# An unrolled program with a new step order in a fused graph-attention and transformer kernel

**Profile.** One profiled execution on the slowest core, in us unless ns is written; L12 is line 12 of the kernel. 1 busy time (PEld: TensorE's weight loads), 2 busy tenths in 40 slices (PEclk: granted clock), 3 DMA queues, 4 the chain that ended last, 5 costly groups with the idle time before them and its releaser, 6 DMA issues.

```text
span 653.9 us, 10746 instructions
## 1 busy us (share of the span) xinstructions
PE 533.7 (82%) x3780; PEld 449.7 (69%) x3780; DVE 401.3 (61%) x752; ACT 222.7 (34%) x421; POOL 223.6 (34%) x185
## 2 busy tenths in 40 slices
PE   2868837889798979897989799879989697768667
PEld 0757725669686878686868786778778685666457
DVE  5576837467666776775867576767666653544112
ACT  2232110544144324523263416340634153203320
POOL 1161460146321643155215620462245321421012
PEclk9965855799799989997999999998999898879759
DMA  6631070304220241016020702070206210330000
GB/s 207 220 120 47 2 160 1 94 2 115 48 76 5 82 80 56 23 54 107 2 76 0 160 2 76 0 160 0 78 0 132 28 34 2 95 66 19 1 1 17
DMA packets 36169, 40.00 MB, mean 61 GB/s; under 512 B 3328, under 2 KB 32552, under 8 KB 35888
## 3 DMA queue, kind: packets, MB, share of 16 engines
q1 hardware_dynamic: 36144, 39.66, 24.0%
HBM read 28.87 MB, written 10.52 MB: 60 GB/s over the span
## 4 chain that ended last, share of the span: by engine, by line
PE 45%; DVE 19%; DMA 14%; issue 8%; SPq 5%; POOL 4%; ACT 4%; DVEq 0%; POOLq 0%; ACTq 0%
PE ps L1167 16%; DMA kst<-qk_d 9%; PE ps L1413 7%; PE ps L1429 5%; PE ps L1388 5%; DVE nm L1010 5%; DMA qk_d<-ya 4%; SPq L328 3%; PE ps L1329 3%; PE ps L1317 2%; PE ps L1302 2%; POOL splz L411 2%; SPq L325 1%; DVE xr L961 1%; DVE msk L841 1%
## 5 line engine op out<-in xcount | busy, mean ns | idle before, releaser
L1010 DVE TENSOR_REDUCE nm<-ps 128x2 f32<-128x512 f32 x128 | 83.2, 688 | 42.4 <-PE ps L1388 42.2
L1167 PE MATMUL ps<-splz,wh 128*128 128x256 f32 x512 | 101.9, 297 | 7.7 <-POOL splz L411 6.4
L1388 PE MATMUL ps<-kst,qst 96*128 96x256 f32 x256 | 62.5, 354 | 42.9 <-DMA kst<-qk_d 37.7
L1167 PEld LDWEIGHTS ps<-splz,wh 128*128 128x128 f32 x512 | 84.4, 202 | 9.7 <-issue 7.0
L411 POOL TENSOR_TENSOR hs<-g,hs 128x512 fp32r<-128x512 f32 x32 | 41.0, 1280 | 125.1 <-DVE hs L742 125.1
L638 ACT ACTIVATE ya<-ps 128x512 f32<-128x512 f32 x128 | 69.5, 595 | 40.4 <-PE ps L1413 38.9
L1388 PEld LDWEIGHTS ps<-kst,qst 96*128 96x128 f32 x256 | 46.1, 231 | 53.4 <-DMA kst<-qk_d 21.8
L1167 PE MATMUL ps<-splz,wl 128*128 128x256 f32 x256 | 75.0, 293 | 0.0
L675 ACT ACTIVATE g<-ps 128x512 f32<-128x512 f32 x32 | 19.1, 598 | 140.9 <-PE ps L1167 140.8
L1413 PE MATMUL ps<-qst,kst 100*128 100x256 f32 x256 | 54.6, 324 | 4.8 <-issue 1.7
L1167 PE MATMUL ps<-wh,hs 128*128 128x256 f32 x256 | 57.2, 300 | 1.0 <-POOL hs L411 1.0
(11 more groups left out here) (154 smaller groups left out, 1109.3 us busy)
## 6 DMA issues: line engine op xcount, KB each, us to landing
qk_d<-ya SPq DMA_DIRECT2D x16, 512.0 KB, 3.1
qst<-qk_d SPq DMA_DIRECT2D x24, 256.0 KB, 5.1
kst<-qk_d SPq DMA_DIRECT2D x48, 128.0 KB, 5.7
x_tok<-x SPq DMA_DIRECT2D x8, 256.0 KB, 3.9
x_add<-x SPq DMA_DIRECT2D x8, 256.0 KB, 3.8
result<-xr SPq DMA_DIRECT2D x8, 256.0 KB, 2.2
adjR<-adj SPq DMA_DIRECT2D x8, 220.0 KB, 3.2
adjC<-adj SPq DMA_DIRECT2D x8, 220.0 KB, 3.6
```

The lines of the kernel that those rows point to most:

```text
L1010: dve.tensor_reduce(nm[:, :, h], ps[:, h % 2].rearrange("p (c s) -> p c s", c=TC), AX.X, ALU.max, negate=True).then_inc(mx_ok.sem, 1)
L1167: ins = pe.matmul(dst, lhs(a, k), rhs(c, k), start=first_ and n == 0 and m == 0, stop=last_ and n == len(ks) - 1 and m == 2, **kw)
L1388: ins = pe.matmul(ps[:, bk, c * S:(c + 1) * S], qst[0:96, h // 2, c * P:(c + 1) * P], kst[0:96, h, :], start=True, stop=True)
```

**Old kernel.**

- median of 3 runs: 655.46 us (652.37 to 662.97)
- span of the profiled execution: 653.9 us
- instructions: 10746
- mean granted TensorE clock: 0.896 of 2.4 GHz
- transfers: 40.00 MB, mean 61 GB/s

**Task.**

```python
# layer 0: graph attention over the first 20 tokens, two directions
q_exp = jnp.where(row_zero[..., None], 0.0, q[:, None, :])      # row_zero: sum of a row of x is 0
self_feat = concatenate([x, q_exp]) @ W_self.T + b_self
for d in range(2):
    A = adj or its transpose, first 20 columns                   # 11 edge labels
    aff = where(A.sum(-1) > 0, qh @ kh / 4, NEG) + A @ w_bias + b_bias
    output += einsum(softmax(aff), self_feat[:, :20], Wout[d]) + bout
x = x + relu(output)
# layer 1: adaptive RMS norm, rotary attention with 16 heads of 16, gated MLP of 1024
scale, shift = split(silu(cond @ w1 + b1) @ w2 + b2)             # one pair for each norm
nx = rmsnorm(x) * weight * (1 + scale) + shift
x = x + attention(rope(nx @ wq + bq), rope(nx @ wk + bk), nx @ wv + bv) @ wo + bo
nx = second rmsnorm of x
x = x + (gelu(nx @ w_gate) * (nx @ w_up)) @ w_down
```

**Patch.** The program is written anew around the same arithmetic.

- **Unrolled.** The hardware loop goes; each engine's list names step and batch (`gate(0, 0)(2)`), 731 steps on TensorE.
- **New order.** q/k/v of a batch come ahead of the transposed scores of the batch before; the first layer runs up to three batches ahead of the scores; the MLP runs two batches behind q/k/v and is woven between scores and transposed scores.
- **Banks.** q/k/v use the MLP's banks 5, 6 and 7; `wo`, `oT`, `nz` join bank 2. `qk` waits for the MLP three batches back; `hidden` and `down` wait until q/k/v two batches ahead are read (`qkv_ahead`).
- **Stacks by halves.** Stores of q and k go apart, 18 loads per batch replace nine, and each half of the heads waits for its own half of the transposed scores before (`q_stack`, `k_stack`).
- **Condition outside TensorE.** The query product of all batches is formed once as a column; `nz_store` and `nz_load` spread the row flags over partitions through DRAM, GpSimd's `nzq` multiplies flags by the column and adds the bias, VectorE's `selfc` adds this to the product.
- **Layout on the host.** x also comes transposed, and the adjacency comes with both directions; `xT`, `nzTt` and `adjT` go.
- **Small products.** `k0` and `v0` become `small`, two times eight matmuls in four column groups, with one transpose (`kT`) and fewer VectorE passes (`kev`, `kb`, `vb`).
- **Moved between engines.** `xl` from VectorE to GpSimd; the MLP's high part (`hhigh`) and two of four `pTc` copies (`pTa`) from VectorE to ScalarE; `selfc` from ScalarE to VectorE; bias of layer 0 to ScalarE (`selfb`), its relu into `x1add`.
- **Residual ring.** Five tiles `res` hold x from the load to the store; x is loaded once, and the sums are made in place.

```diff
-            with eng.Fori(1 - lag, B - lead) as it:
-                round_(it)
...
-                "nx": 2, "qk": (0, 1), "v": 2, "qkT": (0, 1), "nmT": 2, "o": 2, "oT": (0, 1), "aT": 2,
-                "wo": 5, "nz": 6, "g": 5, "u": 6, "d": 7}
...
+                "nx": 7, "qk": (5, 6), "v": 7, "qkT": (5, 6), "nmT": 2, "o": 2, "oT": 2, "aT": 2,
+                "wo": 2, "nz": 2, "g": 5, "u": 6, "d": 7}
...
+        def qkv_ahead(b):
+
+            return min(b + BEHIND, B - 1)
...
+            def q_stack(part, at, half):
+                a, z = half * PAIRS // 2, (half + 1) * PAIRS // 2
+
+                def step(b):
+                    before(sp, st_ps, b - 1, 2 * z)
+                    sent = (hi_out, lo_out)[part][0]
+                    sp.wait_ge(sent.sem, sent.at(b))
+                    sp.dma_start(qst[at:at + 32, a:z, :].bitcast(FP32), qk_d[part, 32 * a:32 * z].rearrange("(q r) s -> r q s", r=32)
+                                 ).then_inc(stack_in[half].sem, 16)
+                return step
...
+            def nzq(b):
+
+                pool.wait_ge(nzb_in.sem, nzb_in.at(b))
...
+                for k in range(KC):
+                    ins = pool.tensor_scalar(self32[:, k, :].rearrange("p (c t) -> p c t", c=TC), nzb[:].rearrange("p (t c) -> p c t", c=TC), qc[:, k, b:b + 1], vec[:, V_BS + k:V_BS + k + 1], ALU.mult, ALU.add)
...
+            def hhigh(j):
+                def step(b):
+                    act.wait_ge(hm_ok.sem, hm_ok.at(b, j + 1))
...
+                    act.activation(hs[:, j % 2, 0], g32[:, j % 2], ACT.Copy).then_inc(hh_ok.sem, 1)
...
+            def selfc(b):
+                dve.wait_ge(nzq_ok.sem, nzq_ok.at(b))
+                dve.wait_ge(self_ps.sem, self_ps.at(b))
+                dve.tensor_tensor(self32[:], ps[:, BANK["self"]].rearrange("p (k s) -> p k s", k=KC), self32[:], ALU.add).then_inc(self_ok.sem, 1)
...
+            def small(which):
...
+                    for k in range(KC):
+                        for j in range(4):
+                            ins = pe.matmul(ps[MP * j:MP * (j + 1), bk, 0:P], self32[:, k, 0:MP], wsm[:, which, k, j, :],
+                                            start=k == 0, stop=k == KC - 1)
...
             def qk(c):
                 def step(b):
                     bk = BANK["qk"][c]
-                    if not first(b):
-                        pe.wait_ge(at_ok.sem, at_ok.at(b - 1, c + 1))
+                    before(pe, (gelu_ok, hm_ok)[c], b - 1 - BEHIND)
+                    before(pe, qk_ok, b - 1, c + 1)
...
+                        before(pe, ex_ok, b - 1, H - 1 + h)
...
-                    if h == 0:
-                        pe.wait_ge(stack_in.sem, stack_in.at(b))
+                    if h in (0, H // 2):
+                        half = stack_in[2 * h // H]
+                        pe.wait_ge(half.sem, half.at(b))
...
-                        pe.wait_ge(used_before.sem, used_before.at(b))
+                        before(pe, used, b - 1)
+                        pe.wait_ge(qk_ok.sem, qk_ok.at(qkv_ahead(b), qk_half))
...
+            nmT(3)
+            gate(0, 0)(2)
+            gate(0, 1)(2)
+            up(0, 0)(2)
+            up(0, 1)(2)
+            gate(1, 0)(2)
+            gate(1, 1)(2)
+            selfm(0)(6)
+            st(0)(3)
+            st(1)(3)
+            selfm(1)(6)
```

More of the change, by code:

```diff
@@ L533, in _ @@
+            hlow(2)(7)
+            hlow(3)(7)
         @block.scalar
@@ new lines, in _ @@
+            asums(0)(0)
+            asums(1)(0)
+            rowsum(1)
+            pTc(1)(0)
+            bout()
+            ones(0)()
+            pTc(3)(0)
+            wlow("qk", 0)()
+            yadd(0)
+            wlow("qk", 1)()
+            x1add(0)
+            table()
+            v1_in(0)
+            selfc(1)
+            selfh(1)
+            xr_scaled(0)
+            kev(1)
+            vb(1)
+            kb(1)
+            nxh(0)
+            adjm(1)
+            mask(1)
+            rot(0)(0)
@@ new lines, in _ @@
+            qkadd(1)(5)
+            x1add(6)
+            rowsum(7)
+            hmul(0)(3)
+            selfc(7)
+            selfh(7)
+            hmul(1)(3)
+            kev(7)
+            vb(7)
+            adjm(7)
+            kb(7)
+            mx(0)(5)
+            mx(1)(5)
+            mx(2)(5)
+            mx(3)(5)
+            mask(7)
+            mx(4)(5)
+            mx(5)(5)
+            am(0)(7)
+            onorm(0)(4)
+            v1_in(6)
+            am(1)(7)
+            amax(0)(7)
@@ new lines, in _ @@
+            cond_2()
+            pTt(0)(0)
+            pTt(1)(0)
+            pTt(2)(0)
+            pTt(3)(0)
+            y(0)
+            x1T(0)
+            selfm(0)(1)
+            selfm(1)(1)
+            small(0)(1)
+            small(1)(1)
+            nxT(0)
+            kT(1)
+            q0(0, 0)(1)
+            q0(0, 1)(1)
+            q0(1, 0)(1)
+            q0(1, 1)(1)
+            qk(0)(0)
+            affm(0)(1)
+            qk(1)(0)
+            affm(1)(1)
+            v(0)(0)
@@ new lines, in _ @@
+            pTt(2)(3)
+            pTt(3)(3)
+            s(6)(1)
+            s(7)(1)
+            oT(1)(0)
+            y(3)
+            aT(0)
+            x1T(3)
+            s(8)(1)
+            s(9)(1)
+            qk(0)(2)
+            v(0)(2)
+            qk(1)(2)
+            selfm(0)(4)
+            selfm(1)(4)
+            wo(0)(0)
+            wo(1)(0)
+            small(1)(4)
+            small(0)(4)
+            s(10)(1)
+            s(11)(1)
+            qkT(0)(2)
+            qkT(1)(2)
@@ new lines, in _ @@
+            nzTr(1)
+            v(0)(3)
+            v(1)(3)
+            selfm(0)(5)
+            qkT(0)(3)
+            selfm(1)(5)
+            qkT(1)(3)
+            nmT(2)
+            gate(0, 0)(1)
+            gate(0, 1)(1)
+            up(0, 0)(1)
+            up(0, 1)(1)
+            small(1)(5)
+            gate(1, 0)(1)
+            gate(1, 1)(1)
+            st(0)(2)
+            st(1)(2)
+            small(0)(5)
+            up(1, 0)(1)
+            up(1, 1)(1)
+            kT(5)
@@ new lines, in _ @@
+            wo(1)(3)
+            s(14)(4)
+            s(15)(4)
+            qk(0)(5)
+            qk(1)(5)
+            v(0)(5)
+            nzTr(3)
+            v(1)(5)
+            y(6)
+            qkT(0)(5)
+            qkT(1)(5)
+            x1T(6)
+            nmT(4)
+            gate(0, 0)(3)
+            gate(0, 1)(3)
+            up(0, 0)(3)
+            up(0, 1)(3)
+            gate(1, 0)(3)
+            gate(1, 1)(3)
+            selfm(0)(7)
+            st(0)(4)
+            st(1)(4)
```

2958 lines of the change are left out of this document (2177 added, 781 removed).

**Outcome.** Change in run time: -17.6%.

The kernel after takes 539.4 us (median of 4 runs, 537.0 to 541.3), the kernel before 656.2 us in the same series: a ratio of 0.824, with a 95% interval of 0.819 to 0.829. The forecast was 532 us. The profiled execution of after took 537.0 us, its span is 535.3 us.

A forecast was written before the change was run, and what follows sets the result against it. The old kernel was bound by a serial round per batch, 68.8 us, through the key stack's reload. Start 95, scores of batch 0 26, stretches 350 and end 59 make 530 us of span, so 532 us; range 485 to 592.

The forecast's parts named there:

- Reload: Key stack's reload by halves, under other TensorE work: its wait, 4.7 us a round, and 2.2 of half clock leave.
- The term for the clock: After the reload's wait TensorE runs at 1.2 GHz for some 5 us, which loses 2.2 us a round.
- TensorE's work: Condition, transposes and adjacency work leave TensorE, k0 and v0 shrink: 50.9 us per batch, 4.1 less.
- The other engines: VectorE 43 us per stretch, ScalarE about 30, GpSimd 26 to 29: none reaches TensorE's 50.9 us.
- signs of being wrong: First score after 110 us, TensorE waiting for banks at gate(0,0) or qk(0), or VectorE's reductions ending score-phase waits.
- queues add up: Rival, chance 0.2: VectorE's score-phase work at the old pace and uncovered row maxima add 39 us, giving 570 us.
- The stretches: Seven stretches between row-maxima transposes, mostly priced at TensorE's old 89% use: 350 us in sum.
- The start: First score at 95 us, between 85 and 110, with 61 us of VectorE work ahead of it.
- Row maxima under gate and up: SyncE's queue makes row maxima 0 to 2 us late: zero under gate and up, up to 2 us per stretch without.
- Flags: In SyncE's queue the flag load waits for the flag store to land, 1.9 us, with row maxima behind them.
- The shared banks: Rival, chance 0.05: q/k/v and MLP take turns on banks 5, 6 and 7; 70 us a stretch, 670 us.
- The lock: VectorE blocked by GpSimd on their shared port pair: possibly 7 us more in the sum, taken as zero.

The follow-up runs named there:

- Experiment 1: Kernel after, but both halves of the stack reload wait for all 16 transposed scores of the batch before: 590.8 us, ratio 0.899.
- experiment 10: Kernel before with rounds written out, plus 36 constant-weight products ahead of each batch's first score: 647.2 us, ratio 0.987.
- experiment 9: Kernel after with both reload halves waiting for all transposed scores, plus 40 constant-weight products ahead of the first score of batches 1 to 7: 576.2 us.
- Experiment 3: Kernel after with the self products and the condition's q products computed twice into the same places: 560.4 us, ratio 0.855.
- Experiments 4 and 8: Kernel after with more VectorE reductions: six per batch among the scores (4), 559.7 us; 44 where VectorE was seen idle (8), 543.6 us.
- experiment 7: Kernel after with two of VectorE's preparing steps moved later in its queue at the start: 537.1 us, ratio 0.816.
- experiment 6: Kernel after with TensorE's steps between the row maxima's transpose and the second transposed score moved behind that score: 590.0 us, ratio 0.897.
- experiment 5: Kernel after without the zero-row flags' store to and load from DRAM, flags held at 1: 533.6 us, ratio 0.811.
- experiment 2: Kernel before with its hardware loop replaced by the same rounds written out, same steps and order: 658.9 us, ratio 1.006.

**Why the prediction was right.**

*Reload: right.* The prediction let 4.7 us of wait and 2.2 us of half clock leave each round. The wait left. Experiment 1 shows that the order alone does not do it: without the early half the wait is back. The term for the clock was a little large for the old kernel: experiment 10 has 11.7/8 = 1.5 us a round, with some of the wait left unfilled, and 2.1 in the new order (experiment 9). Half loads were to land 3 to 7.3 us after their issue; they land in 2.5 us at the median, so the margin was wider than I gave it.

*TensorE's work: the size was off.* The prediction took 4.1 us per batch off and divided by 0.89, 4.6 us of time for each batch. Experiment 3 puts about as much back, and it costs 2.6 us per batch. A share of use read from a whole stretch is not the exchange rate for work. That the rest goes into places where VectorE leads is likely, and not shown.

*The other engines: loads right, conclusion too simple.* In stretches 1 to 3 VectorE was to hold 43 us and has 39 to 42; ScalarE 30 and has 28 to 30; GpSimd 26 to 29 and has 27.5 to 30 (the prediction's own terms, 25.85 + 1.28 + two of 0.7 to 1.3, make 28.5 to 29.7). Over all seven stretches VectorE goes from 46 us in the first down to 20 in the last. From "none reaches TensorE's 50.9 us" I took that they lie beside. Experiments 4 and 8 show that for VectorE this holds in the first half of a stretch and not among the scores. One of the prediction's signs of being wrong, that VectorE's reductions end the waits of the scores, did show: 7 waits, 4.3 us in all, too small to move the sum. The rival "queues add up" had its mechanism right, the score phase, and its price wrong: with products of other batches to do, TensorE is busy 95% in the second half of stretch 1, and 83 to 94% in those of the four behind it.

*The stretches: right, partly by compensation.* 352 us against 350, each within 2.1 us. But the 89% were those of before, and taken for all stretches but the first and last. My sums of spacings are 82% (29.7/36.3) to 92% (50.8/55.0) of the measured stretches: the mean was right, and the stretches are not of one kind.

*The start: 7.4 us too short.* The prediction named VectorE's work as what binds it and priced it at 61 us. VectorE is busy 68.6 us ahead of the first score, 7.6 more, so this term was mis-sized by as much as the start was missed. Part of it is operations that ran long beside GpSimd (below). That the extra work is what held the first score is argued from the sizes: experiment 7 takes 3.3 us of it away and moves the first score by 2.7, and this does not reach the end of the run. The other 4.7 us were not undone by any run. The scores of batch 0 came 3 us quicker than priced.

*What I took at zero.* Row maxima under gate and up: zero with them, 4.8 us of wait and the clock without (experiment 6), so much of the result rests on this cover, which the old order had too. The prediction knew the path, 5.4 us, but gave its loss no price of its own; it stands in a rival, together with VectorE's pace. Flags: zero taken, 0 to 2 per stretch as bounds; 5.8 us in all (experiment 5). The shared banks: 1.3 us of waits at most.

*The lock.* The prediction put 7 us at stake on VectorE waiting for GpSimd, and took zero. The Trainium skill, page "SBUF — State Buffer", section "SBUF: two separate sides", calls the port pair that the two share an exclusive lock. The trace has both sides of it. In before all eight masks took 1.2 to 1.3 us; in after the same operation takes 0.20 us at the median and 1.31 at the longest. And a cast of after took 4.01 us while GpSimd ran two operations, rows of VectorE and of GpSimd:

```profile
42.77 4.01 DVE L1409 CAST kst<-const_sb 4x2048 fp32r<-4x2048 f32 x1
```

```profile
42.68 1.28 POOL L595 TENSOR_TENSOR splx<-xTs,splx 128x512 fp32r<-128x512 f32 x1
43.90 1.80 POOL L579 MEMSET kst<- 96x2048 f32 x1
```

The cast ends 1.1 us after the second operation of GpSimd; the other cast of this line takes 1.22 us in all. The rows agree. Where it acted is found by setting each operation of VectorE against the shortest of its kind. All that ran over 0.2 us longer overlap an operation of GpSimd. Ahead of the first score this adds up to 13.1 us in after, 5.2 in before. In the seven stretches it is 1.6 to 6.1 us each; before had 2.4 to 3.0 a round, and about 1 more in its mask. So zero was nearly right for the stretches and wrong for the start, where the mask of 1.31 us and the cast above are part of it. What this costs in time was not measured by itself.

*The account.* Of 116.8 us, the reload with its clock is about 50 by two ways that agree: 51.4 us when it is put back (experiment 1), and 37.7 + 11.7 in the old kernel. The removed TensorE work is about 20 (experiment 3, which adds as much work in the first layer as the change took away). Writing the program out is none (experiment 2). Some 45 us are left, and no experiment undid them one by one: the MLP two batches behind, the banks and the order are one piece, since every engine's queue has to change with them. What speaks for the order as their cause is that the start took in 107 more matmuls at nearly the same busy time, that of the 47.2 us of idle time that TensorE lost 9.5 are not the reload's, and that of the some 23 us that the clock makes, about 11 are not what experiment 10 gave back. That is argued, not shown.

**What to carry to other kernels.**

Price a wait of TensorE like these at its own length plus the products that run at half clock behind it (here 1.5 to 2.1 us each); where it can't be removed, useless products in it already pay. Divide a stretch of the profile into the parts in which different engines are full before turning removed or added work into time: here the same reduction cost 0.8 us per microsecond among the scores and 0.16 where VectorE was idle, and relieving VectorE alone where TensorE was full too gave nothing that could be measured. Don't take the chain's share of a transfer as the gain from removing it.

**What the runs showed of the hardware.**

- After waits of 4.3 to 5.8 us TensorE's granted clock came back at 0.50 and stayed there for 4 to 7 us of work (experiment 1); 40 useless products in each of the seven waits took 14.6 us off the run.
- The store of 1 KB of flags takes 3.3 us at the median, longer than a 64 or 128 KB reload of the stack (2.5), and its load into all partitions 3.9.
- VectorE's four passes of the rotated bias took 3.43 us beside two operations of GpSimd (at 30.8 us in after) and 1.14 us when moved (at 45.2 us in experiment 7).
